# Slab 1's last block read alone, and a new order of VectorE's first work, in an interaction-network kernel

**Profiler page.** The page is one execution under the profiler, slowest core; times in us unless marked ns, Lnnn a source line. Parts: engine busy times, 40 slices in busy tenths (PEclk is TensorE's granted clock), DMA queues, the critical chain, the costliest instruction groups (busy, mean ns, idle before and its releaser), DMA issues.

```text
span 262.8 us, 3834 instructions; the slowest of 8 cores (259.6 to 262.8 us)
## 1 busy us (share of the span) xinstructions
PE 235.4 (90%) x991; PEld 180.4 (69%) x991; DVE 189.6 (72%) x591; ACT 173.9 (66%) x603; POOL 164.9 (63%) x177
## 2 busy tenths in 40 slices
PE   7499959269999799989999859989998999999996
PEld 7377836157778577867778537867786768888875
DVE  0568966067858996698669398798669965778951
ACT  1258815049579865995689266986599668988622
POOL 5255627065885689959884657665755775669760
PEclk9979979858999999999999999999999999999999
DMA  4571656657455955684657955784444444444300
GB/s 117 134 213 30 181 131 131 201 113 212 79 104 116 271 113 97 148 215 80 110 99 189 275 118 97 164 230 107 97 80 80 84 80 80 81 82 90 70 0 3
DMA packets 14608, 32.19 MB, mean 123 GB/s; under 512 B 2121, under 2 KB 4458, under 8 KB 14586
## 3 DMA queue, kind: packets, MB, share of 16 engines
q0 software_dynamic: 5344, 16.26, 33.8%
q1 hardware_dynamic: 9242, 15.69, 19.4%
HBM read 15.29 MB, written 0.92 MB: 62 GB/s over the span
## 4 chain that ended last, share of the span: by engine, by line
PE 41%; DMA 21%; DVE 14%; issue 8%; POOL 7%; ACT 4%; SPq 4%; POOLq 1%; DVEq 0%
DVE prod L799 10%; PE mix L965 10%; PE mix L967 9%; PE mix L966 9%; DMA window_last<-fields_scratch 9%; PE layer_ps L944 6%; DMA fields_scratch<-land 5%; ACT prod L623 4%; SPq L465 3%; DMA land<-in_table,idx 2%; DMA tails<-in_tails 2%; DMA prod<-prod 2%; POOL part L550 2%; POOL land L500 1%; PE mix L916 1%
## 5 line engine op out<-in xcount | busy, mean ns | idle before, releaser
L623 ACT ACTIVATE prod<-mix,x 128x128 f32<-128x128 f32 x492 | 136.4, 385 | 34.8 <-PE mix L967 33.3
L799 DVE SCALAR_TENSOR_TENSOR prod<-mix,x,prod 128x128 f32<-128x128 f32 x404 | 111.1, 342 | 32.0 <-ACT prod L623 15.9
L965 PE MATMUL mix<-w_hi,cur_hi 128*128 128x512 f32 x256 | 114.6, 448 | 9.2 <-DVE prod L799 8.8
L966 PE MATMUL mix<-w_lo,cur_hi 128*128 128x512 f32 x256 | 101.4, 396 | 0.0
L967 PE MATMUL mix<-w_hi,cur_lo 128*128 128x512 f32 x256 | 101.2, 395 | 0.0
L965 PEld LDWEIGHTS mix<-w_hi,cur_hi 128*128 128x128 f32 x256 | 49.1, 192 | 28.9 <-DVE prod L799 13.0
L541 POOL DMA_DIRECT2D prod<-prod x30 | 27.7, 924 | 55.6 <-DVE prod L799 42.4
L966 PEld LDWEIGHTS mix<-w_lo,cur_hi 128*128 128x128 f32 x256 | 49.0, 191 | 15.9 <-issue 7.0
L967 PEld LDWEIGHTS mix<-w_hi,cur_lo 128*128 128x128 f32 x256 | 48.7, 190 | 10.8
L550 POOL TENSOR_TENSOR part<-prod 128x512 f32<-128x512 f32 x30 | 47.0, 1568 | 6.5 <-DMA prod<-prod 6.5
L500 POOL DMA_INDIRECT land<-in_table,idx x32 | 34.3, 1072 | 16.4 <-DVE turning L737 6.1
(11 more groups left out here) (72 smaller groups left out, 118.8 us busy)
## 6 DMA issues: line engine op xcount, KB each, us to landing
prod<-prod POOLq DMA_DIRECT2D x30, 512.0 KB, 5.1
window<-fields_scratch SPq DMA_DIRECT2D x28, 256.0 KB, 5.0
prod<-in_w SPq DMA_DIRECT2D x4, 512.0 KB, 4.9
base<-fields_scratch SPq DMA_DIRECT2D x7, 256.0 KB, 4.1
top<-in_top SPq DMA_DIRECT2D x2, 512.0 KB, 10.1
fields_scratch<-land SPq DMA_DIRECT2D x14, 64.0 KB
base_last<-fields_scratch SPq DMA_DIRECT2D x12, 64.0 KB
window_last<-fields_scratch SPq DMA_DIRECT2D x12, 64.0 KB
```

Of the source, the lines that this page charges most:

```text
L623: op = nc.scalar.activation(prod[:, tile % PROD_TILES, i, cols], mix[(n * STEPS + s) % MIX_BANKS][:, cols], ACT.Copy, scale=scale_of(n, j, h))
L799: nc.vector.scalar_tensor_tensor(so_far, mix[(n * STEPS + s) % MIX_BANKS][:, cols], scale_of(n, j, h), so_far, ALU.mult, ALU.add).then_inc ...
L965: nc.tensor.matmul(bank[:], hi, w1_hi[:, cols], start=True, stop=False)
L966: nc.tensor.matmul(bank[:], hi, w1_lo[:, cols], start=False, stop=False)
```

**Old kernel.**

- time, median of 3 runs: 264.11 us (263.96 to 264.35)
- profiled execution: 265.13 us
- its span, slowest core (core 0): 262.8 us
- spans of the 8 cores: 259.6 to 262.8 us
- busy: TensorE, VectorE, ScalarE, GpSimd: 90%, 72%, 66%, 63%
- mean granted TensorE clock, core 0: 0.968

**Task.**

```python
e = stack([tbl_f[ids[:, f]] for f in range(32)], axis=1)       # 1024 x 32 x 32
x0 = prev = e
for W in (filter_0, filter_1):            # 1024 x 128 and 4096 x 128
    z = einsum('bhd,bmd->bhmd', x0, prev).reshape(b, h * m, d)
    prev = relu(einsum('bpd,pn->bnd', z, W))
    outs.append(prev)
z = sum(concatenate(outs, axis=1), axis=-1)                     # 1024 x 256
h = relu(concatenate([z, dense_ctx], axis=1) @ W_top1 + b_top1)
h = relu(h @ W_top2 + b_top2)
y = h @ W_top3
```

**Patch.** Four things. The last block's rows are ordered by field and then by slab. Slab 1's last block is read, multiplied and used alone (both of its places hold slab 1, as slab 7's did), and the couples are slabs 2 and 3, 4 and 5, 6 and 7; slab 2's pairs get leads of their own that follow from it. VectorE turns half 0 of slab 0 ahead of the folds of the filter, and lowers the first pieces of filter 1 after half 1. Slab 1's gathers go in pairs, after the multiplications of each half, where the second and the fourth waited for copies and for transposes. TensorE's warm-up is 48 transposes.

```diff
--- before.py
+++ after.py
@@ -109,13 +109,13 @@
 EARLY_LEAD = {
     1: LEAD | NO_TURN | {"x0": [22], "pairs": [18, 16, 14, 12, 10], "last high": [9], "last low": [8],
                          "layer 1": [14, 12, 10, 8, 6], "finish": [4], "low": [3], "sum": [-17]},
-    2: LEAD | NO_TURN | {"pairs": [36, 34, 32, 30, 28]},
+    2: LEAD | NO_TURN | {"pairs": [38, 36, 34, 32, 29], "last high": [27], "last low": [25], "layer 1": [26, 23, 20, 18, 15]},
 }
 LATER_LEAD = LEAD | NO_TURN
 FIRST_SUM_AT = 9
 SUM2_AT, FIRST_SUM2_AT = 26, 10
 ADD_AT, ADD_LAG = 3, 3
-WARM_UP = 40
+WARM_UP = 48
 MLP_AFTER = 5
 HALVES = 2
 HALF_COLS = COLS // HALVES
@@ -126,7 +126,7 @@
 GROUPS = HALVES + SLABS - 1
 VECTOR_COPIES = [1, 3]
 W1_HIGH = [2, 4, 6]
-W1_LOW = [2, 2, 5]
+W1_LOW = [2, 4]
 W0_LAST_AT = 1
 W0_HIGH_AT, W0_LOW_AT = 4, 7
 MLP_EARLY = [2, 1, 1]
@@ -150,7 +150,7 @@
             other = (m + s + SHIFTS * t) % FIELDS
             used = np.full(P, True)
         else:
-            block, which, m = np.unravel_index(np.arange(P), (P // FIELDS, TWO, LAST_FIELDS))
+            block, m, which = np.unravel_index(np.arange(P), (P // FIELDS, LAST_FIELDS, TWO))
             other = m + LAST_FIELDS
             used = (block < BLOCKS) & (which == t - FULL)
         a[used, t] = (other * FIELDS + m)[used]
@@ -213,7 +213,7 @@
 
 def has_last(n):
 
-    return n >= EARLY and (n - EARLY) % TWO == 0
+    return n == EARLY or n > EARLY and n % TWO == 0
 
 
 def chunks(n):
@@ -457,13 +457,13 @@
 
             def read_last(n):
 
-                two = [0 if n + 1 == SLABS else slab, TWO]
-                if n + 1 < SLABS:
+                two = [0 if n == EARLY else slab, TWO]
+                if n > EARLY:
                     sp.wait_ge(scratch_written[n + 1], 16 * 2)
                 for to, first in ((base_last, 0), (window_last, LAST_FIELDS)):
                     for block in range(BLOCKS):
                         sp.dma_start(to[block * FIELDS:(block + 1) * FIELDS, n // TWO % 2, :],
-                                     fields(n, first, two, [row, LAST_FIELDS])).then_inc(last_loaded[n], 16)
+                                     fields(n, first, [row, LAST_FIELDS], two)).then_inc(last_loaded[n], 16)
 
             sp.dma_start(ids_sb[:], ids_t).then_inc(ids_loaded, 16)
             sp.wait_ge(ids_loaded, 16)
@@ -577,13 +577,11 @@
             for g in range(SLAB_GATHERS):
                 gather(g)
             pool.wait_ge(multiplied, CHUNKS)
-            gather(SLAB_GATHERS)
-            pool.wait_ge(copied_vector, len(VECTOR_COPIES))
-            gather(SLAB_GATHERS + 1)
+            for i in range(2):
+                gather(SLAB_GATHERS + i)
             pool.wait_ge(multiplied, HALVES * CHUNKS)
-            gather(SLAB_GATHERS + 2)
-            pool.wait_ge(transposed, HALVES * CHUNKS)
-            gather(SLAB_GATHERS + 3)
+            for i in range(2, SLAB_GATHERS):
+                gather(SLAB_GATHERS + i)
             for i, step in enumerate(GATHER_AT):
                 pool.wait_ge(mix_done, step + 1)
                 gather(2 * SLAB_GATHERS + i)
@@ -832,25 +830,29 @@
                 nc.vector.tensor_tensor(cur2[:, LAST_TILE % 2, :], folded[:, 0:UNITS], folded[:, UNITS:],
                                         ALU.add).then_inc(last_folded, 1)
 
+            def turn_half(half):
+                transpose_twice(0, half)
+                for t in range(CHUNKS):
+                    multiply_columns(0, half, t)
+
+            def copy_half(half):
+                for t in VECTOR_COPIES:
+                    copy_first_pairs(half, t)
+
+            turn_half(0)
             dve.wait_ge(fold_loaded, 16 * 2)
             nc.vector.tensor_tensor(w0[:, 0:FULL, :], folds[:, 0, :, :], folds[:, 1, :, :], ALU.add).then_inc(w0_ready, 1)
             nc.vector.tensor_tensor(w0_tail[:], tails[:, 0, :], tails[:, 1, :], ALU.add).then_inc(w0_ready, 1)
-            lowered = 0
-            for half in range(HALVES):
-                for k in range(lowered, W1_LOW[half]):
-                    low_w1(k)
-                lowered = W1_LOW[half]
-                transpose_twice(0, half)
-                for t in range(CHUNKS):
-                    multiply_columns(0, half, t)
-                if half > 0:
-                    split_first(half - 1)
-                for t in VECTOR_COPIES:
-                    copy_first_pairs(half, t)
-            for k in range(lowered, W1_LOW[HALVES]):
+            copy_half(0)
+            turn_half(1)
+            for k in range(W1_LOW[0]):
                 low_w1(k)
-            split_first(HALVES - 1)
-            for k in range(W1_LOW[HALVES], TILE_STEPS):
+            copy_half(1)
+            split_first(0)
+            for k in range(W1_LOW[0], W1_LOW[1]):
+                low_w1(k)
+            split_first(1)
+            for k in range(W1_LOW[1], TILE_STEPS):
                 low_w1(k)
             for n in range(SLABS):
                 for s in range(STEPS):
@@ -944,7 +946,7 @@
                     nc.tensor.matmul(layer1_ps[:], filter0(t), pairs[:, n % 2, t, :], start=(t == 0), stop=False)
                 else:
                     pe.wait_ge(last_low, lasts_before(n + 1))
-                    nc.tensor.matmul(layer1_ps[:], w0_last[:, (n - EARLY) % TWO, :], pairs_last[:],
+                    nc.tensor.matmul(layer1_ps[:], w0_last[:, 0 if n == EARLY else n % TWO, :], pairs_last[:],
                                      start=False, stop=True).then_inc(layer1_done, 1)
 
             def layer2(n, s):
@@ -1077,7 +1079,7 @@
     shared = {
         "table": np.concatenate(tables),
         "folds": folds[:, :, 0:FULL],
-        "tails": folds[0:LAST_FIELDS, :, FULL],
+        "tails": folds[0:TWO * LAST_FIELDS:TWO, :, FULL],
         "last_folds": folds[:, :, FULL:],
         "w1": filter1.transpose(1, 0, 2).reshape(UNITS, W1_PIECES, -1).transpose(1, 0, 2),
         "small": np.concatenate([
```

**Outcome.** Run time went down by 3.8%.

The changed kernel took 254.57 us (median of 4 runs, 253.17 to 255.18), the kernel before 264.23 us beside it: a ratio of 0.962, 95% interval 0.957 to 0.967. The profiled execution took 254.15 us; its slowest core (core 4) spans 251.9 us, the eight cores 246.0 to 251.9 us, at mean granted clocks of 0.98 to 1.00 (0.961 to 0.974 before).

What follows compares the result with a forecast made beforehand. TensorE sets the pace after the first slab; before 62 us a chain of transfers bounds. Gains of 7.5, 2, 1.5 and 2 us sum to 13, less about 3: net 10, predicting 254.3 us (250.8 to 259.5, 8 chances in 10).

Steps and rivals of the forecast that it cites:

- The step that failed: Before slab 1's last block: reading it without waiting for slab 2 removes most of VectorE's 8.3 us idle, counted as 7.5.
- The start, 1.5 us: At the start of slab 0: VectorE turns half 0 without waiting for tails, sums and lowerings, saving 1.5 us.
- The earlier gathers, 2 us: Before slab 1's first windows: last gathers leave about 3 us earlier, removing VectorE's 2.5 us wait, counted as 2.
- The clock, 2 us: In steps behind slab 1's wait: a shorter gap keeps the clock up, three to four steps faster, 2 us.
- The new wait for slab 3, 3 us against: At slab 2's last block, now waiting for slab 3's gathers: with slab 2's pairs moved, takes back about 3 us.
- The warm-up: At TensorE's start: eight more transposes end within its 3.9 us wait for VectorE's first product and cost nothing.

**Why the prediction was right in its number and wrong in its main reason.**

- **The number.** 254.3 us was forecast and 254.57 measured, 10 us of gain and 9.7 (264.1 less 10 is 254.1; the forecast doesn't say where its other 0.2 us are from). The terms of the sum do not account for it as forecast; that the total came out is in the main luck. The place was right as well: on the median core slab 1's layer-1 output is lowered (VectorE splits off its low part, which ends slab 0's stage) at 47.8 us where it was at 60.4, and the stretch after it kept its length (159.7 and 160.7 us up to slab 7).
- **The main cause.** It is the order of rows in the last blocks (16 fields of each of two slabs, read together), a part of the change that the prediction gave no term. It decides how many of the 16 DMA engines share a read of such a block. With that order alone put into the kernel before, the time was 254.00 us for 264.7. The reads went from an outermost count of 2 (slabs) to one of 16 (rows): issued at nearly the same moment, the last of six landed 3.48 us after its issue in place of 9.42, and VectorE's waits for last blocks fell from 13.1 us to 3.0 on the slowest core. While little else than these reads was under way in the kernel before (42 to 44 us), the DMA share was 0.12, about 2 of 16 engines; with the new order it was 0.49 or more from 38 to 60 us on the slowest core. A kernel with the old order whose transfers were each split in two, so that each counts 16 outermost and still reads neighbouring rows, took 256.57 us. Packet counts (336 more for 24 transfers in the new order, 720 more for the 48 split ones) fit one packet for each engine, with 2 engines on an old transfer and 16 on a new one. The Trainium skill, in DMA: Bandwidth & Descriptors, section Why a DMA increments its semaphore by 16 and not by 1, says that a transfer takes the largest number of engines up to 16 that divides the slowest dimension (not of size 1) of both sides. By that rule the old reads, 2 outermost in the scratch, get 2 engines and the new ones 16; the packet counts agree.
- **The step that failed** is the forecast's largest term: slab 1's last block waits because it is read together with slab 2's, and reading it alone saves 7.5 us. The prediction took the 9.4 us of landing as the tail of that dependency and did not ask why they were so long. Two runs show otherwise. With slabs 1 and 2 coupled again in the changed kernel the time was 252.77 us: slab 1's layer-1 output is lowered 3.0 us later (50.8 for 47.8 us), but what follows up to slab 7 is 2.2 us shorter, so once the reads are fast the dependency on slab 2 costs nothing in the time. With slab 1's block alone in the kernel before, the time was 273.77 us for 264.8: the reads, each on few engines, left 9 us earlier and dragged on, at a DMA share of 0.14 from 44 to 48 us, and the write of slab 2 issued behind them at 35.2 us released its reads only at 49.0.
- **The start, 1.5 us.** The forecast was that VectorE turning slab 0's first half ahead of the filter's folds saves 1.5 us. The lead is real and worth nothing in the end. With VectorE's order of before put back into the changed kernel, slab 0's second half was lowered 2.1 us later (21.4 for 19.3 us), slab 1 only 0.2 us later, and the kernel took 252.04 us, no more than with it.
- **The earlier gathers, 2 us.** They were to remove VectorE's wait for slab 1's first windows. Undone in the changed kernel they cost nothing (252.75 us). The wait became shorter on most cores but did not go away: the median of the eight is 2.5 us before, 0.9 after and 1.4 with the gathers undone, so about 0.5 us of the 2 is theirs; on the slowest core it went from 2.5 us (core 0) to 5.0 (core 4).
- **The clock, 2 us.** Right in kind, and near in size as far as the rows tell. Between 28 and 62 us the mean granted clock was 0.80 to 0.85 on the eight cores before; after it is 1.00 on six and 0.90 on cores 3 and 4. Between 24 and 62 us, 10 to 17 matmuls a core came 0.43 us after the one before in the kernel before, and none on those six cores after, where the pace is 0.23; 12 or 13 x 0.20 is an estimate of 2.5 us on the median core. No run measured this share by itself, and with the new order alone 2 to 5 such matmuls stay on seven cores and 11 on the slowest. Where a long wait is left, the clock falls as before: on core 4, after TensorE had waited 5.8 us (the first row below shows 4.2 of them), it was granted at 0.50 over the next five, the lower of the levels 1.2 and 2.4 GHz.

```profile
30.80:35.00 4.20, 0.00 (x0) 0.00 (x0) 0.00 (x0) 0.00 (x0) 0.00 (x0) 0.82 1.00 249
35.00:40.00 5.00, 4.02 (x8) 2.54 (x9) 4.86 (x11) 0.66 (x3) 2.48 (x3) 0.50 0.37 85
```

- **The new wait for slab 3, 3 us against.** The wait came as forecast: slab 2's last block was to be wanted at 53 us and to land at 54 to 57, and on core 0 VectorE waits for it from 52.6 to 56.1 us (2.5 to 3.5 us on the eight cores). Its price was only half of the 3 us. With the block alone, slab 1 is lowered 3.0 us sooner than with the old couples in the changed kernel (47.8 for 50.8), and the stretch from there to slab 7 is 2.2 us longer (159.7 for 157.5): 1.3 us of that between slabs 1 and 2 (23.8 for 22.5), where the wait is, and 1.3 between slabs 3 and 4 (28.3 for 27.0), where VectorE waits for no transfer. The forecast had no term for the second, and its cause stays open. Given early and taken back later, the sum is near zero.
- **Why the other parts don't show in the time.** The metric is the slowest core. In the profiled executions the changed kernel's median core spans 247.2 us, that of the kernel with only the new order 250.0; but the slowest is at 251.9 and 251.2 us, a spread over the cores of 5.9 us with the whole change and 2.5 with the order alone. Core 4, with 5.0 us of waiting for the first windows and a clock of 0.50 behind it, lowers slab 1 at 51.8 us, core 0 at 46.9. What the extra parts of the change give the median core, the core with late windows gives back. Why the windows come later on one core of a launch was not tried. Nor is it settled that these parts are worth nothing together: with one of them undone at a time the kernel took 252.0 to 252.8 us, a ratio of 0.955 to 0.958, and with none of them 254.00, a ratio of 0.9625; the intervals overlap, and up to 2 us may be theirs.
- **The warm-up.** Eight more transposes were forecast to cost and bring nothing; they were not tried alone. The kernel with the new order alone, at 40, shows that the gain doesn't need them.

The forecast's sum came out because the term for slab 1's last block was sized by the wait it was to remove, 7.5 of 8.3 us, and the order of rows removed that wait. The size was read from the trace; that another part of the same change removed the wait was luck. Two more terms, the start and the gathers, brought nothing measurable in the time, and the new wait for slab 3 cost about half of its term.

**What to carry to other kernels.**

Before a wait for a transfer is explained by what it depends on or by a crowd, look at its size, its time and the DMA share while it is under way. Here six reads of 64 KB took 13.3 us from the first issue to the last landing (39.1 to 52.4), and the share was 0.12 while little else was under way: those are transfers on few engines. So look at the outermost count of each side of a transfer; bringing it from 2 to 16 was worth 10.7 us of 264.7 here. The Trainium skill says in DMA: Bandwidth & Descriptors, section Rules for kernel authors, to put a dimension whose size is a multiple of 16 outermost. Compare the cores as well: a part that helps the median core shows in the time only if it helps the slowest. And where a change has several parts, the one that looks like bookkeeping has to be costed too.

**What the runs showed of the hardware that was not expected.**

The number of engines on a transfer seems to be countable from the queue's packets, one more for each engine that takes part: 336 more for 24 transfers whose outermost count went from 2 to 16, 720 more for 48 transfers at 16 in place of 24 at 2, with the same bytes. That each such packet belongs to one engine is inferred from these two counts.

And a narrow transfer, one on few engines, shows as an almost idle set of engines. In the kernel before, with every compute engine idle, the last block's reads were still under way while the DMA share was 0.21:

```profile
47.00:50.00 3.00, 0.43 (x2) 0.01 (x1) 0.00 (x0) 0.00 (x0) 0.00 (x0) 1.00 0.93 289
50.00:52.40 2.40, 0.00 (x0) 0.00 (x0) 0.00 (x0) 0.00 (x0) 0.00 (x0) 0.55 0.21 68
```

The reads of slab 2's windows were issued behind them by 46.7 us, and by their size (five of 256 KB against six of 64 KB) the 289 GB/s from 47 to 50 us should be mostly theirs; the last block's reads, issued by 43.6 us, land at 52.4. In the kernel with slab 1's block alone in the old order it was a write that came late behind such reads: 13.8 us from its first issue to the next read (35.2 to 49.0), at shares of 0.40 from 40 to 44 us and 0.14 from 44 to 48.

The write of a slab to the scratch has an outermost count of 4 and takes 7.6 us for two copies of 64 KB in the kernel before. Whether it is narrow in the same way was not tried.
